# The first handover from attention to feed-forward, done by batch: batch 0 in attention's last steps, batch 1 beside the feed-forward units

## What was changed

Batch 0's output of attention 0 is turned, projected, normed twice, turned and gated in steps G to G + 2 of that attention, and its first up product is issued in step G + 3. Batch 1's goes through the same pieces beside units 0 to 7. The filler matmuls at this place go. The hidden inputs of the units get a buffer of three instead of four, in the tile parts. The index work moves to units 0 and 1, the keys from units 2 and 4 (TensorE) to 5 and 8, the values from 5 and 6 to 10 and 11, the turn of attention 1's first rows and their queries from 9 and 10 to 10 and 11. Counts in waits that only shift with this are left out below.

```diff
...
-        hdT = PR[:, 4096:5120].rearrange("p (s t) -> p s t", s=4)
...
+        hdT = parts[:, :, :].rearrange("p i n -> p (i n)").bitcast(F32)[:, 0:3 * SQ].rearrange("p (s t) -> p s t", s=3)
...
-        NORMS = [(0, 0), (1, 0), (2, 0), (3, 0), (3, 1)] + [(k, 0) for k in range(4, 11)]
+        NORMS = [(0, 0), (1, 0), (2, 0), (1, 1), (2, 1), (3, 0), (3, 1)] + [(k, 0) for k in range(4, 11)]
...
-            def rstd_after(k):
-                first, second, u = rstd[:, 0:NT], rstd[:, NT:2 * NT], ve[:, NT:2 * NT]
-                pool.wait_ge(s.rstd_ready, norm(k))
-                link(pool.tensor_tensor(u, mv[:, :, 1], first, ALU.mult))
+            def rstd_after(k, b=0, tiles=slice(0, NT)):
+                again = slice(NT + tiles.start, NT + tiles.stop)
+                first, second, u = rstd[:, tiles], rstd[:, again], ve[:, again]
+                pool.wait_ge(s.rstd_ready, norm(k, b))
+                link(pool.tensor_tensor(u, mv[:, tiles, 1], first, ALU.mult))
                 link(pool.tensor_tensor(u, u, first, ALU.mult))
                 link(pool.tensor_scalar(u, u, EPS, None, ALU.add))
-                pool.tensor_tensor(second, u, nhalf[:, 0:NT], ALU.pow).then_inc(s.rstd_ready, 1)
+                pool.tensor_tensor(second, u, nhalf[:, tiles], ALU.pow).then_inc(s.rstd_ready, 1)
...
             split_max(0)
-            rstd_of(1)
-            rstd_after(2)
+            for b in range(B):
+                rstd_of(1, b, of_batch(b))
+                rstd_after(2, b, of_batch(b))
...
+            def rows_out(k, b, to, at):
+                act.wait_ge(s.xn_turned, TURNS.index((k, b)) + 1)
+                act.copy(to[:, b * SQ:(b + 1) * SQ], at[:, 0:SQ]).then_inc(s.lnT_ready, 1)
+            def onat_rows_out(b, to, at):
+                act.wait_ge(s.onat_turned, b + 1)
+                act.copy(to[:, 0:SQ], at[:, 0:SQ]).then_inc(s.onatT_ready, 1)
+            def gate_exp0(b):
+                act.wait_ge(s.gate_diff, b + 1)
+                act.activation(gt[:, of_batch(b), 1], gt[:, of_batch(b), 0], ACT.Exp).then_inc(s.gate_exp, 1)
             def attention(a):
                 scale = SCALES[a]
                 for step in range(G + 5):
+                    if a == 0 and step == G:
+                        onat_rows_out(0, zT, bank(0))
+                    if a == 0 and step == G + 2:
+                        act.wait_ge(s.ld_cols, 16)
+                        rows_out(1, 0, lnT, bank(0))
+                        rows_out(2, 0, zT, bank(0))
                     g = step - 2
                     n_units = (UNIT[a + 1] - UNIT[a]) // G
                     for part in range(2):
...
                         queries3(n + 2)
...
             attention(0)
-            onat_out(0)
-            act.wait_ge(s.ld_cols, 16)
-            ln_out(1)
-            ln_out(2)
-            act.wait_ge(s.gate_diff, 1)
-            act.activation(gt[:, :, 1], gt[:, :, 0], ACT.Exp).then_inc(s.gate_exp, 1)
-            def rows3_out(b, at):
-                act.wait_ge(s.xn_turned, TURNS.index((3, b)) + 1)
-                act.copy(lnT[:, b * SQ:(b + 1) * SQ], at[:, 0:SQ]).then_inc(s.lnT_ready, 1)
+            gate_exp0(0)
             for n in range(NUNIT):
                 e = n % E
...
-                if n == 10:
-                    rows3_out(0, bank(7))
-            rows3_out(1, bank(4))
+                if n == 1:
+                    onat_rows_out(1, OT, bank(7))
+                if n == 4:
+                    rows_out(1, 1, lnT, bank(7))
+                if n == 5:
+                    rows_out(2, 1, zT, bank(7))
+                if n == 6:
+                    gate_exp0(1)
+                if n == 11:
+                    rows_out(3, 0, lnT, bank(7))
+            rows_out(3, 1, lnT, bank(4))
             warm(ACT.Exp)
             attention(1)
             onat_out(1)
...
                             for u in range(part * n_banks // 8, (part + 1) * n_banks // 8):
                                 max_bank(a, step, u)
                         if a == 1 and step == 0 and part == 2:
-                            rows3_normalised(1)
+                            batch_normalised(3, 1)
+                        if a == 0 and step == G + 1 and part == 1:
+                            batch_normalised(1, 0)
+                        if a == 0 and step == G + 2 and part == 0:
+                            batch_normalised2(0)
                         g = step - 4
                         if 0 <= g < G:
...
                                 dve.tensor_tensor(to, o[:, :, :, 0:HD],
                                                   rden[:, :, :].unsqueeze(3).to_broadcast([P, 2, 4, HD]),
                                                   ALU.mult).then_inc(s.o_ready, 1)
+                                if a == 0 and step == G:
+                                    batch_projected0(0, bank(1))
+                                if a == 0 and step == G + 2:
+                                    dve.wait_ge(s.ld_cols, 16)
+                                    hidden_input(0)
+                                    hidden_input(1)
+                                    gate0(0, bank(5)[:, 0:2 * E])
...
+            def batch_variances(b):
+                for t in (2 * b, 2 * b + 1):
+                    i = dve.bn_stats(st6[:, t, :], x[:, t, :])
+                link(i)
+                for t in (2 * b, 2 * b + 1):
+                    i = dve.bn_aggr(mv[:, t, :], st6[:, t, :])
+                i.then_inc(s.var_ready, 1)
+            def batch_normalised(k, b):
+                dve.wait_ge(s.rstd_ready, norm(k, b) + 1)
+                for t in (2 * b, 2 * b + 1):
+                    i = dve.tensor_scalar(xn[:, t, :], x[:, t, :], mv[:, t, 0:1], rstd[:, t:t + 1],
+                                          ALU.subtract, ALU.mult)
+                i.then_inc(s.xn_ready, 1)
+            def batch_projected0(b, at):
+                dve.wait_ge(s.proj_ready, b + 1)
+                i = dve.tensor_tensor(x[:, of_batch(b), :], x[:, of_batch(b), :],
+                                      at[:, 0:SQ].rearrange("p (t n) -> p t n", t=2), ALU.add)
+                link(i) if b == 0 else signal(i, 'x_ready')
+                batch_variances(b)
+            def batch_normalised2(b):
+                dve.wait_ge(s.xn_turned, TURNS.index((1, b)) + 1)
+                dve.wait_ge(s.rstd_ready, norm(2, b) + 1)
+                for t in (2 * b, 2 * b + 1):
+                    i = dve.tensor_scalar(xn[:, t, :], xn[:, t, :], rstd[:, NT + t:NT + t + 1], None, ALU.mult)
+                i.then_inc(s.xn_ready, 1)
+            def gate0(b, logits):
+                dve.wait_ge(s.logit_ready, b + 1)
+                link(dve.tensor_copy(lg[:, of_batch(b), 0:E], logits.rearrange("p (t e) -> p t e", t=2)))
+                top8(lg, 2 * b, 2 * b + 2)
+                signal(dve.tensor_tensor(gt[:, of_batch(b), 0], v8[:, of_batch(b), 1], v8[:, of_batch(b), 0],
+                                         ALU.subtract), 'gate_diff')
+                one_hots(2, 2 * b, 2 * b + 2)
+            def gate0_weights(b):
+                g1, g2 = gt[:, of_batch(b), 1], gt[:, of_batch(b), 2]
+                dve.wait_ge(s.gate_exp, b + 1)
+                link(dve.tensor_scalar(g2, g1, 1.0, None, ALU.add))
+                link(dve.reciprocal(g2, g2))
+                link(dve.tensor_tensor(g1, g1, g2, ALU.mult))
+                mix(2, 1, 2 * b, 2 * b + 2)
+                signal(dve.tensor_tensor(comb[:, of_batch(b), 0:E], comb[:, of_batch(b), 0:E],
+                                         RB["alpha"].unsqueeze(1).to_broadcast([P, 2, E]), ALU.mult), 'comb_ready')
+            def hidden_input(n):
+                b, e = divmod(n, E)
+                if n % E == 0:
+                    dve.wait_ge(s.lnT_ready, TURNS.index((2, b)))
+                if n >= 3:
+                    dve.wait_ge(s.h_ready, 2 * (n - 2))
+                dve.tensor_scalar(hdT[:, n % 3, :], zT[:, b * SQ:(b + 1) * SQ], CB["ln0_w"][:, e:e + 1],
+                                  CB["ln0_b"][:, e:e + 1], ALU.mult, ALU.add).then_inc(s.hd_ready, 1)
...
             attention(0)
-            project(0)
-            normalise(1)
-            dve.wait_ge(s.xn_ready, 2)
-            dve.wait_ge(s.xn_turned, 2)
-            normalised_again(2, xn)
-            dve.wait_ge(s.ld_cols, 16)
-            dve.wait_ge(s.logit_ready, 1)
-            link(dve.tensor_copy(lg[:, :, 0:E], bank(2)[:, 0:NT * E].rearrange("p (t e) -> p t e", t=NT)))
-            top8(lg)
-            signal(dve.tensor_tensor(gt[:, :, 0], v8[:, :, 1], v8[:, :, 0], ALU.subtract), 'gate_diff')
-            def hidden_input(n):
-                b, e = divmod(n, E)
-                if n >= 4:
-                    dve.wait_ge(s.h_ready, 2 * (n - 3))
-                dve.tensor_scalar(hdT[:, n % 4, :], zT[:, b * SQ:(b + 1) * SQ], CB["ln0_w"][:, e:e + 1],
-                                  CB["ln0_b"][:, e:e + 1], ALU.mult, ALU.add).then_inc(s.hd_ready, 1)
```

(236 more changed lines are left out.)

## The computation

```python
# x (2, 256, 128); ctx (2, 512, 128); H = 16 heads of 8; E = 8 experts, F = 512, top 2
def L0_xattn(values, keys, query, w_out, b_out):
    energy = einsum('nqhd,nkhd->nhqk', q, k)
    attn = softmax(energy / sqrt(128), axis=3)
    return einsum('nhql,nlhd->nqhd', attn, v).reshape(N, q_len, 128) @ w_out.T + b_out

def L0_ffn(x, Wg, alpha, ln_w, ln_b, fc1_w, fc1_b, fc2_w, fc2_b):
    top_vals, top_idx = top_k(x @ Wg, 2)
    comb = einsum('tke,tk->te', one_hot(top_idx), softmax(top_vals)) * alpha
    for e in range(8):
        hdn = layernorm(x, ln_w[e], ln_b[e])
        a = gelu(hdn @ fc1_w[e] + fc1_b[e])
        out = out + (a @ fc2_w[e] + fc2_b[e]) * comb[:, e:e + 1]
    return out

x = x + L0_xattn(ctx, ctx, layernorm(x), ...)
x = x + L0_ffn(layernorm(x), ...)
x = x + L1_xattn(layernorm(x), ctx, ctx, ...)   # q = Q @ Wq + bq; k = ctx @ Wk + bk; v = ctx @ Wv + bv
...
```

## Baseline

| what | value |
|---|---|
| time, median of 3 runs | 581.47 us |
| the profiled execution's own time | 583.43 us |
| its span in the profile | 581.7 us |
| TensorE matmul busy | 513.0 us (88%) |
| VectorE busy | 349.8 us (60%) |
| ScalarE busy | 308.4 us (53%) |
| GpSimd busy | 60.2 us (10%) |
| mean granted TensorE clock | 0.968 of full speed |

### Its profile

One profiled execution on the slowest core, in us unless ns is written; L12 is line 12 of the kernel. 1 busy time (PEld: TensorE's weight loads), 2 busy tenths in 40 slices (PEclk: granted clock), 3 DMA queues, 4 the chain that ended last, 5 costly groups with the idle time before them and its releaser, 6 DMA issues.

```text
span 581.7 us, 9083 instructions
## 1 busy us (share of the span) xinstructions
PE 513.0 (88%) x3298; PEld 299.5 (51%) x3298; DVE 349.8 (60%) x892; ACT 308.4 (53%) x528; POOL 60.2 (10%) x153
## 2 busy tenths in 40 slices
PE   6779986989997999698978699999999958978997
PEld 2234443879963444343743234555556545544665
DVE  6757723494677775388235647677783476532654
ACT  7347781534422878237356269778782054553411
POOL 4031102000001110000081000000001220000000
PEclk9979999999998999989998799999999988998999
DMA  4669101043113100000000000000000500000000
GB/s 141 192 196 414 65 2 32 1 129 90 51 53 117 57 2 1 0 2 0 1 1 1 0 1 1 1 1 2 1 2 10 207 2 1 1 1 1 1 1 18
DMA packets 11468, 26.16 MB, mean 45 GB/s; under 512 B 2113, under 2 KB 6593, under 8 KB 10785
## 3 DMA queue, kind: packets, MB, share of 16 engines
q1 hardware_dynamic: 11424, 25.59, 13.2%
HBM read 22.44 MB, written 3.15 MB: 44 GB/s over the span
## 4 chain that ended last, share of the span: by engine, by line
PE 71%; DVE 13%; ACT 5%; issue 4%; DMA 2%; POOL 2%; SPq 1%; DVEq 0%; ACTq 0%; POOLq 0%
PE ps L1682 5%; PE ps L1693 5%; PE ps L1708 5%; PE ps L1563 5%; PE ps L2076 5%; PE ps L1631 4%; PE ps L1818 4%; PE ps L1806 4%; PE ps L1545 3%; DVE mxs L879 3%; PE ps L2085 2%; PE ps L1758 2%; PE ps L1952 2%; PE ps L1574 2%; PE ps L1768 2%
## 5 line engine op out<-in xcount | busy, mean ns | idle before, releaser
L879 DVE TENSOR_REDUCE mxs<-ps 128x1 f32<-128x512 f32 x128 | 81.8, 683 | 25.2 <-PE ps L1563 24.0
L580 ACT ACTIVATE PR<-ps 128x1024 f32<-128x1024 f32 x80 | 77.3, 976 | 34.9 <-PE ps L1545 17.2
L969 DVE TENSOR_REDUCE nm<-ps 128x1 f32<-128x512 f32 x64 | 41.1, 684 | 25.8 <-PE ps L1682 25.8
L1563 PE MATMUL ps<-Kst,Qst 84*128 84x512 bf16 x128 | 49.6, 395 | 7.3 <-DVE mxs L879 5.2
L621 ACT COPY PR<-ps 128x512 f32<-128x512 f32 x64 | 37.8, 594 | 16.9 <-PE ps L1693 16.9
L629 ACT ACTIVATE Qst<-ps,nm 128x512 f32<-128x512 f32 x64 | 45.3, 708 | 1.5 <-DVE nm L969 1.3
L1545 PE MATMUL ps<-Qst,Kst 84*128 84x256 bf16 x256 | 45.8, 273 | 0.3
L669 ACT ACTIVATE PR<-ps,cols_t 128x256 f32<-128x256 f32 x64 | 26.8, 470 | 32.3 <-PE ps L1806 31.9
L589 ACT COPY Qst<-ps 12x1024 bf16<-12x1024 bf16 x24 | 24.0, 999 | 30.6 <-PE ps L1604 30.6
L1693 PEld LDWEIGHTS ps<-const_t,Qst 128*128 128x128 f32 x256 | 27.4, 140 | 24.2 <-DVE Qst L952 11.8
L1768 PE MATMUL ps<-ctxT,const_t 128*128 128x512 f32 x66 | 33.2, 651 | 5.8 <-DMA const_t<-in_const 5.8
(11 more groups left out here) (359 smaller groups left out, 858.4 us busy)
## 6 DMA issues: line engine op xcount, KB each, us to landing
Kst<-k_rows SPq DMA_DIRECT2D x48, 96.0 KB
FC<-in_fc SPq DMA_DIRECT2D x2, 2048.0 KB, 12.0
Qst<-q_rows SPq DMA_DIRECT2D x48, 48.0 KB
FC<-in_w SPq DMA_DIRECT2D x1, 2048.0 KB, 7.7
k_rows<-REP SPq DMA_DIRECT2D x12, 128.0 KB, 2.5
REP<-in_w SPq DMA_DIRECT2D x1, 1536.0 KB, 6.4
q_rows<-REP SPq DMA_DIRECT2D x20, 64.0 KB, 2.0
FC<-in_w2e SPq DMA_DIRECT2D x1, 1024.0 KB, 9.7
```

What stands on the lines that cost most here:

```text
L580: act.activation(PRg[:, g % 2, u * 1024:u * 1024 + width], bank(3 + 2 * (n % 2), 2)[:, 0:width], ACT.Exp, scale=scale).then_inc(s.p_ready, 1)
L879: i = dve.tensor_reduce(m[:, u // 4, u % 4:u % 4 + 1], bank(n % 2), AX_X, ALU.max)
L1563: pe.matmul(bank(n % 2), Qst[0:ROWS_A, b, h, q0:q0 + P], Kst[0:ROWS_A, b, h, :], start=True, stop=True).then_inc(s.smax_ready, 1)
```

## On the chip

Faster: a run takes 2.8% less time than it did.

The changed kernel takes 565.43 us (median of 4 runs, 564.86 to 566.35) against 581.33 us for the kernel before beside it (581.16 to 582.87): a ratio of 0.972 (95% interval 0.970 to 0.974), 15.9 us less. Timed a second time, with more runs of both, it took 566.24 us against 580.60 us: 0.975 (0.972 to 0.977), 14.4 us less. The forecast was 571.5 us with a range of 568 to 576, so the way was right and the size too small.

The account below looks back on a forecast made before the run. It took a serial chain to bound the handover and TensorE the units. Its terms, -11.3 + 2.1 + 0.8 - 2.0, gave -10.4 us; with half a microsecond left for attention 1, it predicted 571.5 us, range 568 to 576.

Parts of the forecast that it names:

- The handover: Between attention 0 and the feed-forward: batch 0's chain begun at about 90.5 us starts the first down at 94.6, not 105.9: -11.3 us.
- both terms: At attention 0's end: drain lengthened by 0.5 to 1 us, then 4.1 us left from attention's last write to first down.
- Batch 1's pieces between the units: In the feed-forward units, on a full TensorE: three half turns, half the projection and half the logits cost 2.1 us.
- The second gate Exp: Amid the units' Gelus on ScalarE, which idles 1.81 us per unit: two more table loads of 1.28 us cost 0.8 us.
- VectorE's pile of index work and key split: At the first values matmul: TensorE's 1.99 us wait goes as this work is spread over later units, -2.0 us.
- Attention 1: At attention 1: keys and queries arrive later, for which half a microsecond was left.
- the two prices that were too high: In the feed-forward units: 2.1 us for batch 1's chain and 0.8 us for the second gate Exp's table loads.
- net of -9.9 us: Whole kernel: the sum of -10.4 us with half a microsecond left for later keys and queries at attention 1.

## Looking back

### Why the direction was right and the size too small

The main cause: batch 0's serial chain (turn, project, norm, turn, gate, norm, turn) now runs while TensorE is still in the last steps of the first attention. From the same values product of that attention to the first down product of the feed-forward the kernel took 31.10 us before and 19.65 us after, in both profiles of the changed kernel. With batch 0's pieces put back behind the attention alone, and batch 1 left beside the units, it took 28.56 us, and the kernel 576.5 us instead of 565.4. Two smaller causes are the index work moved away from the key splits (2.2 us) and one query product issued earlier in attention 1 (1.7 us); batch 1's pieces between the units cost 1.5 us.

- **The handover, forecast at -11.3 us, measured -11.45: the size is right, in part by luck.** The forecast let attention's last write slip by 0.5 to 1 us, to about 90.5 us, and put 4.1 us from there to the first down product, at 94.6 us; it started at 93.81. The changed kernel began the stretch 0.65 us earlier by no merit of its own. Inside the stretch both terms missed, against each other. Batch 0's pieces lengthened attention's last steps by 1.1 us up to the end of the last values product, and by 2.5 us up to the last write (from 15.1 to 17.6 us behind the start of the stretch), as the first unit's up product stood ahead of the last output's turn. For that this up product was done already, and from the end of the last write, 91.75 us, to the first down product it was 2.1 us and not 4.1.
- **Half-wide steps are the smaller part of what was measured, and not cleanly measured.** Two row tiles in a step instead of four, with the fillers gone, save 2.5 us (31.10 to 28.56) where the chain stands bare. That bare chain is dear for a second reason: TensorE was busy for 0.71 of 4.33 us in it, the granted clock then was 0.50 for 3.8 us, and the first two up products took 5.79 us instead of 3.69. So of the 8.9 us that the overlap is worth here at least about 2.1 are the clock that it keeps up; a half-wide bare chain with fillers might save some 4.6 us, an estimate from these figures that no run tested. The Trainium skill, "TensorE: Matmul & The Clock Gate", section "What's actually happening", has TensorE at 1.2 GHz when it has been idle and 2.4 when it is kept busy; by that rule, the trace agrees.
- **Batch 1's pieces between the units, forecast at +2.1 us: over-sized.** The price was taken from pieces that stood alone with their latency, halved. Between units they overlap with their neighbours. Without the wait for VectorE the old units took 58.37 us with 402 matmul records, and the new ones take 59.83 to 59.84 us with 416: +1.5 us for the 14 records of batch 1.
- **The second gate Exp, forecast at +0.8 us: nothing.** ScalarE loads two tables of 1.28 us for it and resumes its Gelus at 116.75 us, 2.84 us after the last one, and TensorE is busy without a gap all through the units. An idle 1.81 us per unit on ScalarE is not its whole slack: its Gelus are also done well ahead of the down product that needs them (at 113.91 us for the one at 117.24). The Trainium skill, "ScalarE: Activation LUTs", section "What ACT_TABLE_LOAD costs", gives 1283 ns for the load and another 1380 ns of drain, 2.66 us for a switch. The load is as the trace has it; two switches with the Exp between them took 2.84 us in all here, so the drain does not show in this place, and the measurement decides.
- **VectorE's pile of index work and key split, forecast at -2.0 us: right.** TensorE waited 1.99 us for it. With the index work alone moved to an early unit of the old kernel, the units went from 60.60 to 58.37 us, and the kernel from 580.6 to 578.9 us.
- **Attention 1, forecast at +0.5 us for keys and queries that arrive later: the wrong sign, and the step that failed.** The forecast had nothing for the product for batch 1's queries, which moved the other way, from step 1 to step 0 of attention 1. VectorE, which reduces the row maxima in program order, had stood idle for 1.57 us in front of the query split, and TensorE waited 2.94 us for the maxima behind it; in the changed kernel VectorE does not wait there and TensorE waits 1.72 us. With this one line put back in the changed kernel the stretch from the last unit to attention 1's first values product was 25.67 us instead of 23.95, at the same clock; before it was 25.68. The later keys and values caused no wait that shows: the old kernel with this line and the early index work, its keys and values where they were, took the same 23.95 us.
- **The rest lies outside these stretches and goes with the clock; why is open.** The three stretches give -11.45 - 0.77 - 1.73 = -13.95 us. The first comparison gave 15.9 us (its interval, 14.9 to 17.4, leaves 13.95 out) and the second 14.4. The part behind attention 1, 343.70 us in the profile before and 340.90 after, has the same instructions. It took 340.85 and 340.86 us in two kernels that kept the old handover, and 341.56 in the changed kernel's second profile. It goes with the granted clock: 340.9 to 341.1 us at 0.97, 341.6 to 343.7 at 0.96, 344.7 at 0.95. So the profiles do not give its 2.8 us to the change. But chance alone is not shown either. The changed kernel's ten timed runs had a mean granted clock of 0.972 to 0.979, the 28 of the kernel before in the later comparisons 0.961 to 0.974. The earlier query product was worth more in timed runs than its 1.73 us: 2.8 to 3.7 us in the changed kernel, and 2.4 us in the old one with the index work early (578.9 to 576.5). A clock that falls less often behind the shorter wait is a guess that no run tests.

So the forecast's net of -9.9 us should have been about -14. Of the 4 us, 1.4 are in the two prices that were too high (0.6 and 0.8), 2.2 in attention 1 with its wrong sign; the rest of the sum holds to some tenths. With attention 1 alone put right the forecast would have been 569.3 us instead of 571.5. The 0.4 to 2 us that the comparisons gave beyond -14 were in no term of it.

### What to carry to other kernels

Where a pipeline drains and a serial chain over independent batches follows, start the first batch's chain in the drain: its pieces made the drain 1.1 us longer here by the end of the last values product and took 8.9 us off the bare chain, which also let TensorE's granted clock fall to 0.50. Read every moved issue in a diff for its direction: a single matmul product issued three slots of the attention loop earlier was worth 1.7 us or more, because an in-order VectorE stood waiting for it. Price work between back-to-back matmuls by the distance between neighbours in the chain of waits and not by durations that contain an isolated start.

### What was unexpected of the hardware

- Two profiles of one instruction stream differ by microseconds far from any edit. The first 75 us, with the same instructions in all kernels here, ended between 72.12 us (clock 0.98) and 75.86 us (0.96), and the start of attention 1, with the queries early, took 22.5 us at a clock of 1.00, 23.95 at 0.93 and 25.32 at 0.87. Stretches with TensorE busy all the way at full clock repeated to 0.01 us. The Trainium skill, "TensorE: Matmul & The Clock Gate", section "What's actually happening", says that the clock's behaviour at the start varies from run to run of one kernel; these windows show such variation in the middle of a kernel too.
- One f32 matmul in the program stands as two in the trace: 28 fillers of 128x512 were 56 records and 24.3 us, 0.43 us for each record.
